# A routed feed-forward layer: routing and expert tiles joined in one block and written out without a loop

**Profiler page.** One profiled execution on the slowest core, in us unless ns is written; L12 is line 12 of the kernel. 1 busy time (PEld: TensorE's weight loads), 2 busy tenths in 40 slices (PEclk: granted clock), 3 DMA queues, 4 the chain that ended last, 5 costly groups with the idle time before them and its releaser, 6 DMA issues. The chain is left out here.

```text
span 1122.6 us, 19375 instructions
## 1 busy us (share of the span) xinstructions
PE 845.1 (75%) x5804; PEld 754.3 (67%) x5806; DVE 713.9 (64%) x1594; ACT 453.6 (40%) x839; POOL 479.6 (43%) x730
## 2 busy tenths in 40 slices
PE   1899999999999149999999999999600000048885
PEld 0698989989989138999989999989600000036764
DVE  3477878878878227777777777777368810026664
ACT  3445545556453025655556554564211000023432
POOL 5323324223230264654456655452212067716665
PEclk9799999999999669999999999999755555569998
DMA  2800000000000570110000110000000011133231
GB/s 66 193 11 11 19 9 9 19 9 9 9 1 1 88 125 23 29 29 20 20 19 19 28 28 19 9 1 1 0 16 1 0 44 55 53 121 84 81 84 32
DMA packets 48969, 39.14 MB, mean 35 GB/s; under 512 B 7826, under 2 KB 42260, under 8 KB 48672
## 3 DMA queue, kind: packets, MB, share of 16 engines
q1 hardware_dynamic: 44320, 29.57, 11.2%
q0 software_dynamic: 4608, 9.06, 2.5%
HBM read 20.76 MB, written 13.91 MB: 31 GB/s over the span
## 5 line engine op out<-in xcount | busy, mean ns | idle before, releaser
L341 POOL TENSOR_SCALAR kexp<-self_kt,gmask,bkg 64x512 f32<-64x512 f32 x64 | 48.9, 791 | 188.5 <-ACT self_kt L594 188.5
L416 PE MATMUL self_sc<-kexp,qexp 128*128 128x256 f32 x512 | 128.5, 395 | 0.5 <-issue 0.5
L455 PE MATMUL self_po<-vb,self_pts 128*128 128x36 f32 x1024 | 122.1, 276 | 1.6 <-DVE ctx L733 1.6
L455 PEld LDWEIGHTS self_po<-vb,self_pts 128*128 128x128 f32 x1024 | 121.4, 195 | 1.9 <-DVE ctx L733 1.9
L455 PE MATMUL cross_po<-vb,cross_pts 128*128 128x36 f32 x1024 | 121.0, 275 | 2.0 <-DVE cross_c L733 2.0
L416 PE MATMUL cross_sc<-kexp,qexp 128*128 128x256 f32 x512 | 122.1, 381 | 0.3 <-issue 0.3
L455 PEld LDWEIGHTS cross_po<-vb,cross_pts 128*128 128x128 f32 x1024 | 120.2, 193 | 2.3 <-DVE cross_c L733 2.3
L639 ACT ACTIVATE cross_pts<-cross_pt 128x512 f32<-128x512 f32 x128 | 68.9, 589 | 106.1 <-PE cross_pt L428 106.1
L709 DVE TENSOR_REDUCE cross_mx<-cross_sc 128x16 f32<-128x1024 f32 x64 | 78.4, 1225 | 51.3 <-PE cross_sc L416 50.5
L416 PEld LDWEIGHTS self_sc<-kexp,qexp 128*128 128x128 f32 x512 | 95.7, 195 | 18.6 <-issue 8.0
L416 PEld LDWEIGHTS cross_sc<-kexp,qexp 128*128 128x128 f32 x512 | 94.0, 191 | 17.8 <-issue 7.8
(11 more groups left out here) (193 smaller groups left out, 1759.3 us busy)
## 6 DMA issues: line engine op xcount, KB each, us to landing
sorted_rows<-pad SPq DMA_DIRECT2D x1, 4752.0 KB, 20.9
row<-sorted_rows SPq DMA_DIRECT2D x72, 66.0 KB, 1.9
self_xin<-x_tiles_dram SPq DMA_DIRECT2D x16, 256.0 KB, 2.8
cross_xin<-x_rows_dram SPq DMA_DIRECT2D x16, 256.0 KB, 2.6
cross_ct<-ctx_turned_dram SPq DMA_DIRECT2D x16, 256.0 KB, 2.6
ctxt<-ctx SPq DMA_DIRECT2D x56, 64.0 KB, 3.1
w<-w_dram SPq DMA_DIRECT2D x2, 1024.0 KB, 5.8
out_dram<-orow,row POOLq DMA_INDIRECT x72, 2.3
```

What stands on the lines that cost most here:

```text
L341: nc.gpsimd.tensor_scalar(m.kexp[64:128, fu, :, 1, g, :], kt[64:128, :].rearrange("p (b k) -> p b k", b=UB), m.gmask[64:128, g:g + 1], m.b ...
L416: last = nc.tensor.matmul(sc[c % 2][:, jj, :, b, :], m.qexp[:, u, 2 * c + b, 2 * jj:2 * jj + 2, :], m.kexp[:, u, 2 * c + b, jj, :, :], sta ...
L455: last = nc.tensor.matmul(po[:, 2 * OW * 2 * h:2 * OW * 2 * (h + 1)], pts[:, c % 2, jj, g, :], m.vb[:, u, c, h, :, :, :], start=True, stop ...
```

**Timings so far.**

| | us |
|---|---|
| median of 3 runs (lowest, highest) | 1122.43 (1122.08, 1124.6) |
| the profiled execution's own time | 1124.42 |
| its span in the trace | 1122.6 |
| TensorE busy in the span | 845.1 (75%) |
| VectorE busy | 713.9 (64%) |
| GpSimd busy | 479.6 (43%) |
| ScalarE busy | 453.6 (40%) |
| the 64 sorting transfers (L847): GpSimd busy | 61.7 |
| the 72 output scatters (L1131): GpSimd busy | 71.1 |

**Task.**

```python
def _L0_ffn_ref(x, Wg, W1, W2):
    B, S, D = x.shape
    E = Wg.shape[1]                      # 8
    T = B * S                            # 8192
    cap = max(1, T // E)                 # 1024
    xt = x.reshape(T, D)
    probs = jax.nn.softmax(xt @ Wg, axis=-1)
    pT = probs.T
    _, top_idx = jax.lax.top_k(pT, cap)  # each expert takes its 1024 best tokens
    sel = jnp.zeros((E, T), dtype=bool).at[jnp.arange(E)[:, None], top_idx].set(True)
    masked = jnp.where(sel, pT, -jnp.inf)
    assigned = sel.any(axis=0)
    tok2exp = jnp.where(assigned, jnp.argmax(masked, axis=0), jnp.argmax(pT, axis=0))
    weights = jnp.take_along_axis(probs, tok2exp[:, None], axis=1)[:, 0]
    out = jnp.zeros_like(xt)
    for e in range(E):
        gate = jnp.where(tok2exp == e, weights, 0.0)
        h = jax.nn.gelu(xt @ W1[e], approximate=False) @ W2[e]
        out = out + gate[:, None] * h
    return out.reshape(B, S, D)

x = x + _L0_attn_ref(_layernorm(x), ...)
x = x + _L0_xattn_ref(_layernorm(x), ctx_1024, ctx_1024, mask, ...)
x = x + _L0_ffn_ref(_layernorm(x), L0_ffn_Wg, L0_ffn_W1, L0_ffn_W2)
```

**Patch.** The two blocks become one. The weight loads are issued in the routing, behind the transfers of the probabilities; the tables of waits and semaphores are joined, and the matmul accumulators share eight banks. The row loads wait for the 64 sorting transfers, and GpSimd goes from the sorting transfers to the output scatters with a wait for each finished tile alone. All tiles are written out in the program of each engine, so all waits compare with constants and each tile's weight offset is read into a register once. There are 71 tiles in place of 72. A GELU of one column behind the last counting round loads ScalarE's table. VectorE's normalize step waits for the transpose two tiles back and no longer for the copy of it. In the diff the removed second block, shown above in full, is cut.

```diff
--- before.py
+++ after.py
@@ -26,7 +26,7 @@
 E, FF = 8, 256
 TILES = B * T // P
 CAP = B * T // E
-NT = TILES + E
+NT = TILES + E - 1
 ROW = D + 4
 MEAN, RSTD, WEIGHT, INDEX = range(D, ROW)
 BITS = 30
@@ -753,7 +753,7 @@
 EXACT = "counts to 512, which float16 holds exactly"
 
 
-def routing(nc, a, m):
+def routing_and_experts(nc, a, m, out):
 
 
     with ExitStack() as stack:
@@ -765,10 +765,28 @@
             s.sem(n) for n in ("shifted_logits", "probs_moved", "thr_back", "hot_ready", "counted_hot"))
         probs_done, thr_done, rows_done, slots_done, scattered = (
             s.sem(n) for n in ("probs_done", "thr_done", "rows_done", "slots_done", "scattered"))
-        ps_c = s.ps("ps_c", [P, 2, E * UNITS])
-        ps_n = s.ps("ps_n", [P, 512])
-        ps_w = s.ps("ps_w", [P, E, TILES])
-        ps_s = s.ps("ps_s", [P, E, TILES])
+        tiles_done = s.sem("tiles_done")
+        w_loaded, xn_ready, xt_ready, xt_copied = (s.sem("e_" + n) for n in ("w_loaded", "xn_ready", "xt_ready", "xt_copied"))
+        h_ready, gelu_ready, turned, ht_copied = (s.sem("e_" + n) for n in ("h_ready", "gelu_ready", "turned", "ht_copied"))
+        y_ready, o_ready = s.sem("e_y_ready"), s.sem("e_o_ready")
+        row_loaded = [s.sem(f"row_loaded{i}") for i in range(RING)]
+        out_scattered = [s.sem(f"out_scattered{i}") for i in range(RING)]
+        banks = [s.ps(f"bank{i}", [P, 512]) for i in range(8)]
+        ps_c = banks[0][:, 0:2 * E * UNITS].rearrange("p (j n) -> p j n", j=2)
+        ps_n = banks[1]
+        ps_w, ps_s = (banks[i][:, :].rearrange("p (e t) -> p e t", e=E) for i in (2, 3))
+        px = [banks[i][:, 0:P] for i in (0, 1)]
+        ph = [banks[i][:, 0:FF] for i in (2, 3)]
+        pg = [banks[i][:, 0:2 * P].rearrange("p (f n) -> p f n", f=2) for i in (4, 5)]
+        py = [banks[i][:, 0:D] for i in (6, 7)]
+        w1 = s.sb("w1", [P, E, FF])
+        w2 = s.sb("w2", [P, E, 2, D])
+        row = s.sb("row", [P, RING, ROW])
+        xn = s.sb("e_xn", [P, 2, D])
+        xt = s.sb("e_xt", [P, 2, P])
+        hs = s.sb("hs", [P, 2, FF])
+        ht = s.sb("ht", [P, 2, 2, P])
+        orow = s.sb("orow", [P, RING, D])
         lg = m.lg
 
         prx = s.sb("prx", [P, CAP // 2])
@@ -829,7 +847,14 @@
             sp.wait_ge(probs_done, 1)
             for e in range(E):
                 sp.dma_start(prx[16 * e:16 * e + 16, :], pr[:, e, :]).then_inc(probs_moved, 16)
+            sp.dma_start(w1[:, :, :], a["w1"]).then_inc(w_loaded, 16)
+            sp.dma_start(w2[:, :, :, :], a["w2"]).then_inc(w_loaded, 16)
             sp.wait_ge(tables, 16 * 4)
+            sp.wait_ge(scattered, 16 * TILES)
+            for n in range(NT):
+                c = n % RING
+                wait(sp, out_scattered[c], 16 * (n // RING))
+                sp.dma_start(row[:, c, :], m.sorted[P * n:P * n + P, :]).then_inc(row_loaded[c], 16)
 
         @block.gpsimd
         def _(pool):
@@ -846,7 +871,13 @@
             for t in range(TILES):
                 nc.gpsimd.indirect_dma_start(m.sorted, bass.IndirectOffsetOnAxis(ap=slots[:, t:t + 1], axis=0),
                                              m.rows[:, t // UT, t % UT, :], None).then_inc(scattered, 16)
-            pool.wait_ge(scattered, 16 * TILES)
+            for n in range(NT):
+                c = n % RING
+                pool.wait_ge(o_ready, n + 1)
+                nc.gpsimd.indirect_dma_start(out, bass.IndirectOffsetOnAxis(ap=row[:, c, INDEX:ROW].bitcast(I32), axis=0),
+                                             orow[:, c, :], None, bounds_check=B * T - 1, oob_is_err=False).then_inc(out_scattered[c], 16)
+            for c in range(RING):
+                pool.wait_ge(out_scattered[c], 16 * len(range(c, NT, RING)))
 
         @block.tensor
         def _(pe):
@@ -874,6 +905,37 @@
             nc.tensor.matmul(ps_w[:, :, :], m.beforeb[:, :], hotb[:, :, :], start=True, stop=True).then_inc(counted_hot, 1)
             nc.tensor.matmul(ps_s[:, :, :], m.onesb[:, :], hotb[:, :, :], start=True, stop=True).then_inc(counted_hot, 1)
 
+            pe.wait_ge(w_loaded, 32)
+            pe.wait_ge(tiles_done, 1)
+            weights = {}
+            w1_flat = w1[:, :, :].rearrange("p e n -> p (e n)")
+            w2_flat = w2[:, :, :, :].rearrange("p e f n -> p (e f n)")
+
+            for n in range(NT + 4):
+                if n < NT:
+                    pe.wait_ge(xn_ready, n + 1)
+                    nc.tensor.transpose(px[n % 2], xn[:, n % 2, :], m.ident[:, :]).then_inc(xt_ready, 1)
+                i = n - 4
+                if i >= 0:
+                    pe.wait_ge(ht_copied, i + 1)
+                    for f in range(2):
+                        last = nc.tensor.matmul(py[i % 2], ht[:, i % 2, f, :],
+                                                w2_flat[:, D * f:][:, bass.ds(weights[i], D)], start=(f == 0), stop=(f == 1))
+                    last.then_inc(y_ready, 1)
+                i = n - 1
+                if 0 <= i < NT:
+                    pe.wait_ge(xt_copied, i + 1)
+                    nc.tensor.matmul(ph[i % 2], xt[:, i % 2, :], w1_flat[:, bass.ds(weights[i], FF)],
+                                     start=True, stop=True).then_inc(h_ready, 1)
+                i = n - 2
+                if 0 <= i < NT:
+                    pe.wait_ge(gelu_ready, i + 1)
+                    for f in range(2):
+                        last = nc.tensor.transpose(pg[i % 2][:, f, :], hs[:, i % 2, P * f:P * f + P], m.ident[:, :])
+                    last.then_inc(turned, 1)
+                if n < NT:
+                    weights[n] = pe.value_load(m.tile_weights[0:1, n:n + 1], min_val=0, max_val=(E - 1) * FF)
+
         @block.scalar
         def _(act):
             act.wait_ge(shifted_logits, 1)
@@ -885,6 +947,19 @@
                     act.wait_ge(third_counted, i)
                 with nc.allow_low_precision(reason=EXACT):
                     nc.scalar.activation(hita[:, :], hitp[:, :], ACT.Copy, accum_out=cntx[:, 3:4]).then_inc(third_counted, 1)
+
+            act.wait_ge(third_counted, ROUNDS)
+            nc.scalar.activation(hita[:, 0:1], hitp[:, 0:1], ACT.Gelu)
+            for n in range(NT + 1):
+                if n < NT:
+                    act.wait_ge(xt_ready, n + 1)
+                    wait(act, h_ready, n - 1)
+                    nc.scalar.activation(xt[:, n % 2, :], px[n % 2], ACT.Copy).then_inc(xt_copied, 1)
+                i = n - 1
+                if i >= 0:
+                    act.wait_ge(h_ready, i + 1)
+                    wait(act, turned, i - 1)
+                    nc.scalar.activation(hs[:, i % 2, :], ph[i % 2], ACT.Gelu).then_inc(gelu_ready, 1)
 
         @block.vector
         def _(dve):
@@ -999,140 +1074,27 @@
             then(nc.vector.tensor_tensor(past[:, :, :], tau[:, :].unsqueeze(2).broadcast_to([P, NT, E]),
                                          ends[:, :].unsqueeze(1).broadcast_to([P, NT, E]), ALU.is_ge))
             then(nc.vector.tensor_reduce(tile_e[:, :], past[:, :, :], AX.X, ALU.add))
-            then(nc.vector.tensor_scalar(m.tile_weights[:, :], tile_e[:, :], float(E - 1), float(FF), ALU.min, ALU.mult))
-
-
-def experts(nc, a, m, out):
...
+            nc.vector.tensor_scalar(m.tile_weights[:, :], tile_e[:, :], float(E - 1), float(FF), ALU.min, ALU.mult).then_inc(tiles_done, 1)
+
+            for n in range(NT + 5):
+                if n < NT:
+                    c = n % RING
+                    dve.wait_ge(row_loaded[c], 16 * (n // RING + 1))
+                    wait(dve, xt_ready, n - 1)
+                    nc.vector.tensor_scalar(xn[:, n % 2, :], row[:, c, 0:D], row[:, c, MEAN:MEAN + 1], row[:, c, RSTD:RSTD + 1],
                                             ALU.subtract, ALU.mult).then_inc(xn_ready, 1)
+                i = n - 5
+                if i >= 0:
+                    at = i % RING
+                    dve.wait_ge(y_ready, i + 1)
+                    wait(dve, out_scattered[at], 16 * (i // RING))
+                    nc.vector.scalar_tensor_tensor(out=orow[:, at, :], in0=py[i % 2], scalar=row[:, at, WEIGHT:WEIGHT + 1],
                                                    in1=row[:, at, 0:D], op0=ALU.mult, op1=ALU.add).then_inc(o_ready, 1)
                 i = n - 3
+                if 0 <= i < NT:
+                    dve.wait_ge(turned, i + 1)
                     wait(dve, y_ready, i - 1)
+                    nc.vector.tensor_copy(ht[:, i % 2, :, :], pg[i % 2]).then_inc(ht_copied, 1)
 
 
 def decoder_layer(nc, a, out):
@@ -1178,8 +1140,7 @@
         attention(nc, a, m, False)
         attention(nc, a, m, True)
         att.close()
-        routing(nc, a, m)
-        experts(nc, a, m, out)
+        routing_and_experts(nc, a, m, out)
         m.ctx = keep
```

More of the change, by code:

```diff
@@ L1001, in _ @@
             then(nc.vector.tensor_reduce(tile_e[:, :], past[:, :, :], AX.X, ALU.add))
-            then(nc.vector.tensor_scalar(m.tile_weights[:, :], tile_e[:, :], float(E - 1), float(FF), ALU.min, ALU.mult))
-def experts(nc, a, m, out):
```

(12 more changed lines are left out.)

**Predicted.** The prediction took the last 140 us, without overlap across the two blocks and then paced by GpSimd's scatters, as the bound. Gains of 10.0, 1.2 and 19.2 us, together 30.4, turn 1122.4 into 1092 us, range 1086 to 1100.

**After the run.** Change in run time: -2.8%.

| | before | after |
|---|---|---|
| median of 4 runs each, us (lowest, highest) | 1122.76 (1122.08, 1124.6) | 1091.85 (1088.02, 1094.55) |
| span of the profiled execution, us | 1122.6 | 1092.2 |

The ratio is 0.972 with a 95% interval of 0.968 to 0.976: 30.9 us faster by the medians, 30.4 us between the two profiled spans.

What follows compares the result with a forecast made beforehand.

Steps and rivals of the forecast that it cites:

- The pace: From first to last output scatter: written out, 70 intervals at 1.29 us take 90.3 instead of 109.48, 19.2 us gained.
- code that has to be brought in: Alternative for the stalls where the loop wraps: fetching code causes them, so they stay; about 1109 us, no chance given.
- The junction: From the last sorting transfer to the first row in VectorE: first row at about 987.2 instead of 997.18, 10.0 us gained.
- The fill: From first row to first scatter: 6.2 us instead of 7.43 with ScalarE's table load moved into the routing, 1.2 us gained.
- The strongest way to the other side: Written-out code stalls engines at every tile: 1.75 us each, 122.5 us for 70 intervals, 1124 in all; slower given 0.03.

**Why the prediction held in its sum, and which of its terms did not.**

The prediction was 1092 us, within 1086 to 1100; the measured median was 1091.85. Of its three terms one was exact, one right and too small, and one had the wrong sign. That the sum came so close is in part luck: two errors of 1.4 and 1.8 us offset each other, and the changed kernel's own runs lie between 1088.0 and 1094.6 us.

**The pace: 19.2 us forecast, 19.22 found.** The step was that GpSimd's scatters, 1.29 us apart wherever nothing stops them, set the pace once the loop is gone. They do: 70 intervals took 90.26 us, 1.289 each, where 72 scatters had taken 109.48 us from first to last. GpSimd's idle time between them is 0.30 to 0.32 us throughout. One tile less is 1.29 us of the gain.

**What the loop lost was put down to its wrapping; that was the right place and not the cause.** The prediction counted about 18 us as lost where the loop wraps, and named code that has to be brought in as the alternative, at about 1109 us (by its own terms nearly 1110). In the main it is neither the jump nor the code. With the loop kept and only the repeated reads of the weight offsets taken away, the 72 scatters took 92.86 us in place of 109.48, and the kernel 1105.72 us: 16.6 us are the reads, and 1.3 us are all that the loop itself costs, about 0.3 at each of its four jumps back. At the head of each pass TensorE read five offsets from memory into registers again, each right in front of the matmul that needs it, and stood 0.49 to 0.81 us at each. The change reads each offset once, ahead of its use by a matmul or more, and these waits, 15.3 us in the middle 80 us of the stage before, shrink to 0.2. The Trainium skill, page "DMA: Bandwidth & Descriptors", section "Latency and other measured facts", gives a `tensor_load` a floor of about 600 ns; that these register reads are such loads is taken for granted here, as the profile doesn't show them. The idle time in front of the second matmul, 0.62 to 0.81 us in the loop, agrees with that. Where the reads were put into the written-out code it was 0.41 to 0.62; if the floor holds there, a part of a read lies beside other work.

The same five reads at every twelfth tile of the written-out code cost between 8.2 and 9.7 us (99.91 us for 70 intervals, with and without a lone pause of GpSimd of 1.43 taken off), little more than half of what they cost in the loop. Reading from fixed addresses within the loop gave back 1.8 us of the difference only. The rest can be argued from the traces: between the reads TensorE does a written-out tile in 1.21 us and catches up with scatters that are 1.289 apart, whereas a tile of the loop takes it 1.28 us, so that what a read costs there is lost for good; and a read's wait is longer in the loop, 3.4 to 3.5 us for the five of a pass against 2.4 to 2.8. Why it is longer is open.

**The junction: 10.0 us forecast, 11.42 found.** The step was that the row load follows the last sorting transfer by its landing of 2.3 us and takes 1.9 us. It took 2.33 and 1.78 us, and the first row reached VectorE 4.14 us after the start of the last sorting transfer; the forecast had put the 0.96 us of that transfer's issue in front of the landing, which runs from its start, and 0.4 us of its own on top. Before it was 15.56 us: 5.7 us more for closing a block and opening the next, and 5.7 us for the weight loads ahead of the first row. This split is read from the rows; no run changed one without the other. With the tiles written out and the two blocks kept, the kernel took 1103.44 us and the junction 15.77, so the remaining 11.6 us to the changed kernel come from joining the blocks and loading early, not from the code without a loop.

**The fill: 1.2 us of gain forecast, 0.58 us of loss found.** This is the step that failed. It took ScalarE's table load of 1.28 us off the path between the first row and the first scatter, as if the rest stayed. But the rest is TensorE at the 1.2 GHz level (granted clock 0.50), and the table load lay mostly beside that: with the early GELU taken out of the changed kernel, and the table load so back in the fill, the fill took 8.63 us against 8.01. What went with the fill's length was the moment at which the clock rose. Without a table load, the fill took 6.93 us in an execution where the clock rose about 3.4 us after TensorE's first transpose, and 8.01 us where it rose after 6.2 us; with one, 7.43 us, 7.96, 8.05, 8.57 and 8.63 us for rises after 4.3, 5.4, 5.5, 7.1 and 7.2 us. By these seven executions a rise that comes 1 us later makes the fill about 0.4 us longer, and the table load adds about 0.2 us at the same rise, an estimate from the two sets of numbers: the rise came 1.9 us later than before, which costs some 0.8 us, and the table load gave 0.2 back. That the rise sets the fill fits all seven; no run moved it on purpose, so it is argued. The Trainium skill, page "ScalarE: Activation LUTs", section "What ACT_TABLE_LOAD costs", gives 1283 ns for the load and 2.66 us for a whole switch. The trace agrees with the load, 1.28 us, but not with the switch: in the kernel before, 1.31 us lie between the end of the copy ahead of the load and the start of the GELU behind it, and the fill lost at most 0.62 us to it.

**The strongest way to the other side**, written-out code that stalls the engines to 1.75 us a tile, didn't come: no stretch of the changed kernel's scatters was slower than 1.29 us a tile but for single intervals of 1.32 and 1.33. The errors of the junction (1.4 us more than forecast) and of the fill (1.8 us less) nearly cancelled, and 0.4 us gained ahead of the change closed the rest. That is luck, and it is why the sum is closer than its terms.

So the main cause of the gain is that TensorE no longer reads the weight offsets again in front of the matmuls: 16.6 of the 30.4 us. Another 11.4 us come from the joined block with the weights loaded during the routing, 1.3 us from the loop itself and 1.3 us from the tile left out; the fill gave 0.6 us back, and 0.4 us were gained ahead of the change.

**What to carry to other kernels.**

When a loop loses time at its head, look at what its body has to fetch again there before blaming the jump: here a value read into a register right in front of its matmul cost up to 0.8 us, a jump back itself about 0.3 us. Keep such values in registers of their own across passes, or read them a tile ahead; that alone took this kernel from 1121.6 to 1105.7 us with its loop kept. And count what stands between two blocks as a term of its own: here, by the rows, half of what could be saved was closing and opening, and half the weight loads that could have been issued long before.

**What the runs showed of the hardware that was not expected.**

TensorE's granted clock rose at different moments in executions of like programs, with the same work ahead of it. Behind the routing, with TensorE idle for 90 us and more, that was 3.4 to 7.2 us after the first transpose. The same shows early in the kernel, in code that no run touched. These are TensorE's windows from 40 to 60 us (window, length, busy time with count, granted clock, DMA share, GB/s), of the kernel after, and then of the same kernel with the loop's repeated reads put back into its written-out code:

```profile
40.00:60.00 20.00, 17.32 (x89) 0.74 0.76 167
```

```profile
40.00:60.00 20.00, 17.32 (x119) 1.00 0.85 169
```

At the same busy time the clock was 0.74 in one and 1.00 in the other, and the first sorting transfer came at 901.30 us in the first and at 896.35 us in the second. These 4.95 us lie ahead of all that was changed, and are of the size of the spread between executions of one kernel. They arise early: a load of the second attention block is issued at 429.14 us in the first and at 424.14 in the second, and the distance stays at 5.0 from there on. That the clock makes them is argued from these windows. A stage that begins with an idle TensorE can't be forecast to 1 us from one trace.
